# A graph network kernel: the combining stage turns and multiplies the summed rows before their mean and deviation are known

## The diff under test

VectorE no longer makes normalized rows. As soon as the tiles of a pair are summed, TensorE turns and multiplies them as they are. VectorE, once mean and 1/deviation of the group are known, takes the product out of PSUM and subtracts mean times the column sums of `w` (worked out once, with three more small steps at the start); ScalarE scales the result by 1/deviation times `dis`. The statistics of a half are taken right behind its sums. ScalarE takes the group's root behind the copies of its five pairs, and its scalings behind that. The turned rows and the products get four buffers each in place of two, and the loops over groups are written out. The same numbers come out but for rounding.

```diff
@@ -1806,22 +1806,21 @@
         w1T = cx.sb("w1T", [P, DC, D])
         w = cx.sb("w", [P, DC, D])
         b1 = cx.sb("b1", [P, DC])
-        project = Project(nc, cx, D, m.ident, w)
-        ps_wt, ps_w = cx.pb("ps_wt", [P, DC, D]), cx.pb("ps_w", [P, DC, D])
-        ps_b = cx.pb("ps_b", [P, D])
-        s_wt, s_w1T, s_both = cx.sem("wt"), cx.sem("w1T"), cx.sem("both")
-        s_whole = cx.sem("whole")
+        sums = cx.sb("sums", [P, D])
+        minus = cx.sb("minus", [P, GT])
+        gain = [cx.sb(f"gain{q}", [P, GT]) for q in range(2)]
+        xT = [cx.sb(f"xT{q}", [P, 4 * P]) for q in range(4)]
+        ps_t = [cx.pb(f"ps_t{p}", [P, 4 * P]) for p in range(2)]
+        ps_h = [cx.pb(f"ps_h{q}", [P, 2, D]) for q in range(4)]
+        s_wt, s_w1T, s_both, s_whole = cx.sem("wt"), cx.sem("w1T"), cx.sem("both"), cx.sem("whole")
+        s_ones, s_sums = cx.sem("ones"), cx.sem("sums")
         s_w, s_list, s_store = cx.sem("w"), cx.sem("list"), cx.sem("store")
         s_first, s_rest = cx.sem("x_first"), cx.sem("x_rest")
         s_var, s_sd, s_ch = cx.sem("var"), cx.sem("sd"), cx.sem("ch")
+        s_new, s_turn, s_xT, s_h = cx.sem("new"), cx.sem("turn"), cx.sem("xT"), cx.sem("h")
+        s_mid, s_post = cx.sem("mid"), cx.sem("post")
         block = stack.enter_context(nc.Block())
-
...
         @block.sync
         def _(sp):
@@ -1832,7 +1831,7 @@
                 sp.dma_start(b1[:, j:j + 1], a["gb1"][j * P:(j + 1) * P].rearrange("(p c) -> p c", c=1)).then_inc(s_w, 16)
             sp.dma_start(m.records[:], m.list_b.rearrange("(p c) t -> p c t", p=P)).then_inc(s_list, 16)
             store_pairs(sp, m.table1, lambda i: m.acc[:, bass.ds(i * (2 * D), 2 * D)].rearrange("p (t d) -> p t d", d=D),
-                        project.s_post, s_store)
+                        s_post, s_store)
             sp.wait_ge(s_list, 16)
 
         @block.gpsimd
@@ -1843,95 +1842,119 @@
         def _(pe):
             pe.wait_ge(s_w, 64)
...
             pe.wait_ge(s_whole, 1)
-            project.tensor(pe)
+            for k in range(DC):
+                ins = nc.tensor.matmul(ps_h[2][:, 0, :], m.ones_f[:], w[:, k, :], start=k == 0, stop=k == DC - 1)
+            ins.then_inc(s_ones, 1)
+
+            def turn(i):
+                pe.wait_ge(s_new, i * 2 + 2)
+                wait(pe, s_xT, i - 1)
+                for k in range(4):
+                    at = (i * 4 + k) * P
+                    ins = nc.tensor.transpose(ps_t[i % 2][:, k * P:(k + 1) * P], m.x[:, at:at + P], m.ident[:])
+                ins.then_inc(s_turn, 1)
+
+            def product(i):
+                pe.wait_ge(s_xT, i + 1)
+                if i < 4:
+                    pe.wait_ge(s_sums, 1)
+                wait(pe, s_mid, i - 3)
+                for k in range(4):
+                    ins = nc.tensor.matmul(ps_h[i % 4][:, k // DC, :], xT[i % 4][:, k * P:(k + 1) * P], w[:, k % DC, :],
+                                           start=k % DC == 0, stop=k % DC == DC - 1)
+                ins.then_inc(s_h, 1)
+
+            for g in range(GROUPS):
+                turn(g * GP)
+                for i in range(g * GP + 1, (g + 1) * GP):
+                    turn(i)
+                    product(i - 1)
+                product((g + 1) * GP - 1)
 
         @block.scalar
         def _(act):
-            def group(g, q):
+            act.wait_ge(s_wt, 1)
+            nc.scalar.activation(w1T[:].rearrange("p j d -> p (j d)"), ps_t[0][:], ACT.Copy).then_inc(s_w1T, 1)
+            act.wait_ge(s_both, 1)
+            nc.scalar.activation(m.gb12[:], ps_h[1][:, 0, :], ACT.Copy)
+            nc.scalar.activation(w[:], ps_h[0][:], ACT.Copy).then_inc(s_whole, 1)
+            act.wait_ge(s_ones, 1)
+            nc.scalar.activation(sums[:], ps_h[2][:, 0, :], ACT.Copy).then_inc(s_sums, 1)
+            for g in range(GROUPS):
+                for i in range(g * GP, (g + 1) * GP):
+                    act.wait_ge(s_turn, i + 1)
+                    wait(act, s_h, i - 3)
+                    nc.scalar.activation(xT[i % 4][:], ps_t[i % 2][:], ACT.Copy).then_inc(s_xT, 1)
                 act.wait_ge(s_var, g + 1)
                 nc.scalar.activation(cx.sd[:], cx.var[:], ACT.Sqrt).then_inc(s_sd, 1)
-                for k in range(GP):
-                    project.copy(act, g * GP + k, (q + k) % 2)
-
-            act.wait_ge(s_wt, 1)
-            nc.scalar.activation(w1T[:], ps_wt[:], ACT.Copy).then_inc(s_w1T, 1)
-            act.wait_ge(s_both, 1)
-            nc.scalar.activation(m.gb12[:], ps_b[:], ACT.Copy)
-            nc.scalar.activation(w[:], ps_w[:], ACT.Copy).then_inc(s_whole, 1)
-            groups(act, group)
+                for i in range(g * GP, (g + 1) * GP):
+                    act.wait_ge(s_mid, i + 1)
+                    for t in (i * 2, i * 2 + 1):
+                        acc = m.acc[:, t * D:(t + 1) * D]
+                        n = t - g * GT
+                        ins = nc.scalar.activation(acc, acc, ACT.Copy, scale=gain[g % 2][:, n:n + 1])
+                    ins.then_inc(s_post, 1)
 
         @block.vector
         def _(dve):
             v = nc.vector
             ch = Chain(dve, s_ch)
-            post = scaled_post(nc, m, project)
-
-            def take(pair, p):
-                dve.wait_ge(project.s_h, pair + 1)
-                post(pair, p).then_inc(project.s_post, 1)
-
-            def group(g, q):
+
+            def group(g):
                 for s in range(2):
                     dve.wait_ge(c.s_in[s], (g + 1) * (16 * CT * 2))
                     for k in range(2):
                         for n in range(CT):
                             t = g * GT + (s * CT + n)
-                            xt = m.x[:, bass.ds(t * D, D)]
-                            ch.step(v.scalar_tensor_tensor(xt, c.rows[s][:, k, n, :], m.out0.weight[k][:, bass.ds(t, 1)],
-                                                           xt, ALU.mult, ALU.add))
-                        ch.wait()
+                            xt = m.x[:, t * D:(t + 1) * D]
+                            ins = v.scalar_tensor_tensor(xt, c.rows[s][:, k, n, :], m.out0.weight[k][:, t:t + 1], xt,
+                                                         ALU.mult, ALU.add)
+                            if k == 0:
+                                ch.step(ins)
+                            else:
+                                ins.then_inc(s_new, 1)
+                        if k == 0:
+                            ch.wait()
+                    dve.wait_ge(s_new, g * GT + (s + 1) * CT)
                     dve.sem_inc(c.s_used[s], 1)
-                for n in range(GT):
-                    ins = v.bn_stats(cx.stats[:, n * 6:(n + 1) * 6], m.x[:, bass.ds((g * GT + n) * D, D)])
-                ch.link(ins)
+                    for n in range(s * CT, (s + 1) * CT):
+                        ins = v.bn_stats(cx.stats[:, n * 6:(n + 1) * 6], m.x[:, (g * GT + n) * D:(g * GT + n + 1) * D])
+                    if s == 1:
+                        ch.link(ins)
                 finish_stats(nc, dve, ch, cx, s_var, s_sd, g, inside=True)
-                for k in range(GP):
-                    pair, p = g * GP + k, (q + k) % 2
-                    wait(dve, project.s_tr, pair - 1)
-                    for n in range(2):
-                        col = k * 2 + n
-                        ins = v.tensor_scalar(project.row[p][:, n, :], m.x[:, bass.ds((g * GT + col) * D, D)],
-                                              cx.mean[:, col:col + 1], cx.rstd[:, col:col + 1], ALU.subtract, ALU.mult)
-                    ins.then_inc(project.s_row, 1)
-                    if not (isinstance(g, int) and k < 2):
-                        take(pair - 2, p)
-
...
+                ch.step(v.tensor_scalar(minus[:], cx.mean[:], -1.0, None, ALU.mult))
+                if g >= 2:
+                    dve.wait_ge(s_post, (g - 1) * GP)
+                ch.link(v.tensor_tensor(gain[g % 2][:], cx.rstd[:], m.dis[:, g * GT:(g + 1) * GT], ALU.mult))
+                if g == 0:
+                    dve.wait_ge(s_sums, 1)
+                for i in range(g * GP, (g + 1) * GP):
+                    dve.wait_ge(s_h, i + 1)
+                    for j in range(2):
+                        t, n = i * 2 + j, i * 2 + j - g * GT
+                        ins = v.scalar_tensor_tensor(m.acc[:, t * D:(t + 1) * D], sums[:], minus[:, n:n + 1],
+                                                     ps_h[i % 4][:, j, :], ALU.mult, ALU.add)
+                    ins.then_inc(s_mid, 1)
+
+            for g in range(GROUPS):
+                dve.wait_ge(s_rest if g else s_first, 16)
+                ch.at(0, 2 * CT + 1 + STAT_LINKS + 2)
+                group(g)
+                ch.end(1)
 
 
 def scale_again(nc, m):
```

More of the change, by code:

```diff
@@ L1816, in combine_and_project @@
         s_var, s_sd, s_ch = cx.sem("var"), cx.sem("sd"), cx.sem("ch")
+        s_new, s_turn, s_xT, s_h = cx.sem("new"), cx.sem("turn"), cx.sem("xT"), cx.sem("h")
+        s_mid, s_post = cx.sem("mid"), cx.sem("post")
```

(13 more changed lines are left out.)

## What the kernel has to compute

```python
out = (weights[:, :, None] * sel).sum(axis=1)      # end of the mixture: two results per node, weighted
x = x + out                                        # the new x
...
h = layernorm(x) @ W1                              # (x - mean) / sqrt(var + 1e-5), then the product
msg = h[src] * (dis[src] * dis[dst])[:, None]      # dis = 1 / sqrt(degree)
out = segment_sum(msg, dst) + b1
z = segment_sum((out @ W2)[src] * norm[:, None], dst) + b2
```

## Baseline

| | us |
|---|---|
| time, median of 3 runs (6298.29 to 6302.15) | 6302.11 |
| the profiled execution: its time, its span | 6293.63, 6291.9 |
| TensorE matmul busy, share of the span | 4862.5, 77% |
| VectorE busy | 3144.1, 50% |
| GpSimd busy | 4153.9, 66% |
| window 3150 to 3340 (the stage is in it): VectorE, GpSimd, TensorE busy | 109.66, 104.64, 72.73 |
| in it: mean of one sum of rows on VectorE (L1892), of one ScalarE copy of 128x256 out of PSUM (L1871), of 128x512 (L465) | 0.480, 0.383, 0.597 |
| in it: all statistics of ten tiles (L1897), next stage's first gather issued at | 3.37, 3334.22 |

### Profiler output for the unedited kernel

One profiled execution on the slowest core, in us unless ns is written; L12 is line 12 of the kernel. 1 busy time (PEld: TensorE's weight loads), 2 busy tenths in 40 slices (PEclk: granted clock), 3 DMA queues, 4 the chain that ended last, 5 costly groups with the idle time before them and its releaser, 6 DMA issues. The chain is left out here.

```text
span 6291.9 us, 107871 instructions
## 1 busy us (share of the span) xinstructions
PE 4862.5 (77%) x22727; PEld 3369.1 (54%) x22728; DVE 3144.1 (50%) x9155; ACT 1669.8 (27%) x3820; POOL 4153.9 (66%) x4332
## 2 busy tenths in 40 slices
PE   5688978888888709999937777877678778844699
PEld 3454337777777608999933333333233333313698
DVE  7687765555555521111155555555455555565354
ACT  0004745555555305555500000000100000001454
POOL 5777767777777567777766777777577777731211
PEclk7767989999999659999966666666566666655899
DMA  6100014433345522111153333333533333334210
GB/s 201 42 1 1 1 42 108 107 107 107 108 107 100 143 82 69 36 38 38 34 166 95 105 105 105 105 105 105 117 105 105 105 105 105 105 54 144 76 34 26
DMA packets 304704, 541.08 MB, mean 86 GB/s; under 512 B 99147, under 2 KB 203817, under 8 KB 303952
## 3 DMA queue, kind: packets, MB, share of 16 engines
q0 software_dynamic: 186448, 395.78, 23.9%
q1 hardware_dynamic: 102880, 130.25, 6.3%
q10 hardware_dynamic: 15264, 13.90, 0.6%
HBM read 443.44 MB, written 97.91 MB: 86 GB/s over the span
## 5 line engine op out<-in xcount | busy, mean ns | idle before, releaser
L851 PE MATMUL conv_ps_o<-all_big 128*128 128x256 f32 x3520 | 1779.6, 617 | 487.7 <-DMA all_big<-table,all_big 235.3
L523 POOL DMA_INDIRECT all_big<-table,all_big x1760 | 1667.0, 947 | 614.9 <-issue 535.5
L851 PEld LDWEIGHTS conv_ps_o<-all_big 128*128 128x128 f32 x3520 | 797.2, 278 | 1469.7 <-DVE all_big L862 1095.8
L871 DVE TENSOR_TENSOR all_big<-all_big,conv_ps_o 128x256 f32 x1760 | 741.1, 421 | 1091.8 <-PE conv_ps_o L851 1000.9
L538 POOL DMA_INDIRECT all_big<-table,all_big x928 | 889.1, 958 | 311.0 <-issue 254.1
L197 POOL DMA_INDIRECT list_b<-first_place_b x831 | 807.7, 972 | 320.1 <-issue 261.1
L197 POOL DMA_INDIRECT list_a<-all_big x491 | 490.7, 999 | 200.2 <-issue 154.4
L670 ACT ACTIVATE all_big<-all_big 128x128 f32<-128x128 bf16 x928 | 493.9, 602 | 322.2 <-PE att_ps_o L624 322.1
L862 DVE TENSOR_SCALAR all_big<-all_lane_row,all_big 128x128 f32<-128x128 f32 x1760 | 524.4, 298 | 15.0 <-issue 14.8
L624 PE MATMUL att_ps_o<-all_big 128*128 128x257 f32 x1856 | 487.7, 409 | 32.5 <-DVE all_big L785 32.2
L785 DVE SCALAR_TENSOR_TENSOR all_big<-all_big,att_ps_o 128x257 f32 x464 | 224.3, 483 | 379.2 <-ACT all_big L686 138.9
(11 more groups left out here) (336 smaller groups left out, 6189.3 us busy)
## 6 DMA issues: line engine op xcount, KB each, us to landing
all_big<-table,all_big POOLq DMA_INDIRECT x2688, 2.8
slots<-pre_blank SPq DMA_DIRECT2D x1, 13568.0 KB
ea_x<-slots SPq DMA_DIRECT2D x106, 128.0 KB
results<-ea_y ACTq DMA_DIRECT2D x106, 128.0 KB
list_b<-first_place_b POOLq DMA_INDIRECT x831, 2.1
table<-all_big SPq DMA_DIRECT2D x50, 256.0 KB
all_big<-in_e0w SPq DMA_DIRECT2D x1, 8192.0 KB, 40.4
all_big<-in_e0w SPq DMA_DIRECT2D x2, 4096.0 KB, 34.5
```

The lines of the kernel that those rows point to most:

```text
L523: pool.indirect_dma_start(out=rows[s][:, j, :], out_offset=None, in_=table, in_offset=bass.IndirectOffsetOnAxis(ap=records[:, u * G + j, 0 ...
L851: ins = nc.tensor.matmul(ps_o[p][:], onehot[p][:, j, :], rows[s][:, j, :], start=j == 0, stop=j == G - 1)
L871: v.tensor_tensor(acc, acc, ps_o[s % 2][:], ALU.add).then_inc(s_acc, 1)
```

## Timing with the edit

Run time stayed within half a per cent, down by 0.21%.

The kernel takes 6284.16 us, median of 15 runs (6280.46 to 6289.55); the kernel before, run beside it, 6298.29 us (6290.63 to 6302.44). The ratio is 0.9979, 95% interval 0.9971 to 0.9987, so 14.1 us less in the medians' difference, and 8 to 18 us by the interval. The profiled execution's span is 6278.8 us, against 6291.9 before.

What follows compares the result with a forecast made beforehand. VectorE's 27.3 us per group against GpSimd's 26, and an exposed tail of 27.2 us, were taken to bound the stage. Saving 6 + 9.5, about 15.5 us of 6302.1, gave 6286.5 us, range 6277 to 6297.

Steps and rivals of the forecast that it cites:

- VectorE's 27.3 us per group, not GpSimd's 26, set the pace: Stage before the change: VectorE needs 27.3 us per group, longer than GpSimd's 26, so GpSimd stands still 8.1 us for buffers.
- the 12 us counted for five pairs: VectorE's time per group before the change: about 12 us of the 27.3 were put down to five pairs.
- some 21 left: VectorE's work per group after the change: some 21 us, so that GpSimd sets the pace.
- 6 of GpSimd's 8.1 us of standing still would go: GpSimd's gathers in the stage: of 8.1 us standing still for buffers VectorE must free, 6 us are saved.
- The tail ends 16 to 20 us after the last landing, 9.5 us less: Behind the last half group's landing: ScalarE's last two scalings end at 16 to 20 us, not 27.2, saving about 9.5.
- Products out of PSUM at 0.48 us: VectorE taking products out of PSUM: still about 0.48 us each, from the 21.9 us row; five pairs at 0.9 us.
- The root, queued behind the fifth copy, comes late: ScalarE's queue: root only after copying the last pair, mean and deviation at 11 to 15 us; late each time in the slower case.
- The sum of 6 us ahead of the landing and 9.5 behind it is what the kernel gains: Whole kernel: 6 us of GpSimd's standing still plus 9.5 us of tail, about 15.5 us of 6302.1.
- the forecast of 15.5 us: Whole kernel: about 15.5 us saved of 6302.1, giving 6286.5 us.
- the four terms of the 27.3 us: VectorE per group before the change: 8.5 us sums, 3.4 statistics, 3.2 small chain, about 12 for five pairs.
- Faster by over 0.2%, most likely: Whole kernel: chance 0.64 of faster by over 0.2%, 0.32 of within 0.2%, 0.04 of slower.
- The other side: TensorE stays slow, VectorE holds the buffers again, 6308 us: Rival: TensorE's short bursts stay slow, VectorE holds buffers over 26 us per group, stage grows 6 us; chance of slower 0.04.

## Afterwards

### Why the prediction was right, and where it was not

The main cause: TensorE turns and multiplies the rows while VectorE still sums, measures and waits for them, instead of after. "Landing" is here the moment at which the rows of the last half group are there, and "tail" the time from it to the next stage. The tail was 31.4 us in the kernel before and 21.1 in the changed one, and the stage went from 171.7 to 155.6 us. With the same light work on VectorE but TensorE held back until the root was taken, 14.3 of these 16.1 us were lost again (stage 169.9), and the kernel was as slow as before (ratio 1.0002, 0.9992 to 1.0011), a loop behind the stage having lost 5.6 us as well (below). The overlap does not do it all by itself: with the overlap kept and the last scaling given back to VectorE the stage took 164.1 us, so 8.5 of the 16.1 were lost, 6.2 of them ahead of the landing, because single gathers on GpSimd took up to 3.5 us.

- *VectorE's 27.3 us per group, not GpSimd's 26, set the pace.* Right. With a third gather buffer in the kernel before, GpSimd hardly waited any more (0.6 us), but VectorE still began a group every 27.2 us, and the stage fell by 3.9 us only. But it was VectorE's chain and not its work: the 12 us counted for five pairs held the waits for TensorE's products, 4.2 to 4.7 us in those groups and 3.9 to 5.4 in the kernel before. Its work was 21.5 us a group, and 18.2 after the change, where the forecast had some 21 left.
- *6 of GpSimd's 8.1 us of standing still would go.* The size was right, 5.85 us less up to the landing, but by luck: two terms that nearly cancel were not in the sum. Standing still fell by 7.5 us (by 4.4 where the trace names VectorE, and by 3.1 that had stood among the "issue" time), and 1.8 us came back because GpSimd's gathers themselves became longer (98.4 us against 96.6).
- *The tail ends 16 to 20 us after the last landing, 9.5 us less.* Right: 16.4 us to ScalarE's last scaling in place of 27.2 to VectorE's, and 10.25 us less to the next stage. The first turn came at 2.6 us, the last pair was turned at 9.3 (8 to 12 were given), VectorE had mean and deviation at 11.4 (11 to 15). TensorE's first product took 3.17 us, the later ones 1.89: the granted clock in the changed kernel's tail was 0.50 (1.2 GHz) from 3293 to 3297 us, after the engine had idled for 6.5 us, 0.59 from 3297 to 3299 and 1.00 (2.4 GHz) behind that. The slow level was left after one product and cost as much before the change (3.34 us for the first product).
- *Products out of PSUM at 0.48 us.* That took the mean duration for the price; the row it was read from has 50 of them in 21.9 us busy, 0.44 each. In the changed kernel one has a duration of 0.475 us, but ten in a row took 4.00, so 0.40 each, and a pair 0.8 us where 0.9 was counted. The durations overlap; busy time over count is the price in a stretch.
- *The root, queued behind the fifth copy, comes late.* Right: VectorE stood 2.46 us for it in the last group and 14.3 us over the five. With the root taken ahead of the fifth copy the tail was 19.4 us and the stage 151.1, 4.5 us less than the changed kernel's 155.6. Of these, 1.8 us are the tail's; 2.7 came ahead of the landing, which was not expected, and 1.4 of those are shorter gathers whose cause was not found.
- *The sum of 6 us ahead of the landing and 9.5 behind it is what the kernel gains.* The step that failed is one left unsaid: that the rest of the program takes the time it took. The stage gained 16.1 us, but a loop of 50 statistics on VectorE four stages on (behind two convolutions, a rescaling and the start of the second routing), with the same code, went from 1.0 us idle to 6.6. With 32 memsets put ahead of the stage's work on VectorE, while it waits for rows anyway, the stage stayed at 155.5 us and the idle time was 1.0 again. So the stage's gain less the loop's loss is 16.1 - 5.6 = 10.5 us, inside the 8 to 18 us by which the kernel became faster; the medians differ by 14.1. That the forecast of 15.5 us lies inside as well is partly luck: it is near the stage's own 16.1, and the measured interval is too wide to show the 5.6 us that it left out. Part of its closeness in time, 6286.5 us against 6284.16, is luck too: it starts from 6302.1, and the kernel before took 6298.29 beside the changed one. (Taken exactly, 6302.1 less 15.5 is 6286.6, and the four terms of the 27.3 us add up to 27.1; neither matters.)
- *Faster by over 0.2%, most likely.* The kernel came out 0.21% faster, but the interval, 0.13 to 0.29%, holds 0.2, so the runs show that it is faster, and not on which side of 0.2% it lies.
- *The other side: TensorE stays slow, VectorE holds the buffers again, 6308 us.* It didn't come. GpSimd stood for a buffer at the start of the second and third groups (2.1 and 1.3 us) and then no more, and VectorE waited 5.5, 4.9 and 6.3 us for the second halves of the last three groups: from there on GpSimd sets the pace.

### What to carry to other kernels

When a linear step follows a normalization, its product can start from the raw rows, and mean and deviation are put on the product; the gain is what then runs under another engine's work and waits, so read it from the exposed end of the stage and from the engine that sets the pace, not from the operations saved. Once such a chain is short, look at the order in each engine's queue: with one small operation, the root, moved ahead of a copy that was less urgent, this stage was 4.5 us shorter. And compare the untouched stages line by line as well: here other instructions ahead of a tight loop, itself untouched, cost 5.6 us, a third of what the change gained in its stage.

### What the runs showed of the hardware

**A gather's instruction on GpSimd can be held up by VectorE.** Most took 0.95 us. Where VectorE went without a pause from its work on one group into the sums of the next, single ones took 2.0 to 3.8 us: two in each of two traces of the changed kernel (2.04 and 2.42, then 2.05 and 2.41), four of 3.5 to 3.8 with VectorE scaling and the stores held back. In both, in the kernel with VectorE scaling and its stores in place, and in the changed kernel with memsets put ahead (three with 32 of them and two with 8, of 1.7 to 2.5 us), every one ended 2.87 to 2.89 us after the group's sums began, whenever it had begun itself. Full DMA engines are not it: with no store under way, and the DMA engines 12 to 16% busy around them, the holdups stayed. The Trainium skill, "SBUF — State Buffer", section "Who interferes with whom", has VectorE and GpSimd share a pair of ports: a VectorE instruction with two inputs in SBUF contends with a GpSimd instruction that reads SBUF, and so does one in a two-port mode. The sums have two inputs in SBUF, and the traces agree in that single gathers beside them were held up. They don't agree with a hold for every gather beside the sums: in the kernel before, gathers beside them took at most 1.2 us, and with three buffers, beside sums in stretches of 8.48 us, 1.17 at most; and with the root taken ahead of the fifth copy, where VectorE goes without a pause into the sums as well, none took over 1.28. What picks the few was not found.

**A tight loop on VectorE can have idle time in every pass by how many instructions stand ahead of it.** The loop of 25 passes with two statistics each took 19.2 us, or with 0.23 us more in a pass 24.8, the same in both traces of the same kernel: 6.6 us idle in the changed kernel, twice, and in the two variants of it that leave VectorE's instructions as they are (TensorE held back, the root moved ahead); 1.0 in five traces of kernels with other VectorE instructions ahead, and 1.4 in a sixth (8 memsets). That other instructions ahead of it change the loop's time is shown by the memsets, 8 or 32 of which take the gaps away; by what means, and which numbers of them are bad, was not.
